# Moving two value and two key projections of part 0 among the query projections of a cross-attention kernel

**Trace summary.** One profiled execution on the slowest core, in us unless ns is written; L12 is line 12 of the kernel. 1 busy time (PEld: TensorE's weight loads), 2 busy tenths in 40 slices (PEclk: granted clock), 3 DMA queues, 4 the chain that ended last, 5 costly groups with the idle time before them and its releaser, 6 DMA issues. The chain is left out here.

```text
span 885.9 us, 14746 instructions; the slowest of 8 cores (877.1 to 885.9 us)
## 1 busy us (share of the span) xinstructions
PE 845.6 (95%) x4926; PEld 671.0 (76%) x4926; DVE 622.8 (70%) x1456; ACT 492.0 (56%) x1016; POOL 413.4 (47%) x446
## 2 busy tenths in 40 slices
PE   7878999999999999999999999999999999999997
PEld 6656777777787777777877777778777778777785
DVE  5675678888557788885577888865779787752443
ACT  3454177877342788773427887734277667631411
POOL 2346217777446277774462777734604432310012
PEclk9999999999999999999999999999999999999999
DMA  8614222223201223232012232320122331220720
GB/s 242 210 60 154 73 71 65 98 78 98 95 24 54 78 68 94 78 99 93 25 53 79 66 95 78 101 91 25 54 66 90 90 112 59 62 104 1 237 98 7
DMA packets 42203, 75.83 MB, mean 86 GB/s; under 512 B 4560, under 2 KB 16848, under 8 KB 41104
## 3 DMA queue, kind: packets, MB, share of 16 engines
q1 hardware_dynamic: 42128, 74.89, 27.5%
HBM read 64.26 MB, written 10.62 MB: 85 GB/s over the span
## 5 line engine op out<-in xcount | busy, mean ns | idle before, releaser
L998 DVE TENSOR_TENSOR x_pT_lo<-x_ps_pT,x_pT_hi 128x512 fp32r<-128x512 f32 x256 | 176.2, 688 | 78.1 <-ACT x_pT_hi L820 72.8
L820 ACT CAST x_pT_hi<-x_ps_pT 128x512 fp32r<-128x512 f32 x256 | 150.0, 586 | 114.4 <-PE x_ps_oT L655 104.0
L630 PE MATMUL x_ps_s<-x_kT_hi,x_q 128*128 128x512 f32 x496 | 207.3, 422 | 1.0 <-DVE x_max_new L982 0.6
L643 PE MATMUL x_ps_pT<-all_ident,all_p 128*128 128x128 f32 x1024 | 155.0, 274 | 5.4 <-DVE x_pT_lo L998 5.0
L643 PEld LDWEIGHTS x_ps_pT<-all_ident,all_p 128*128 128x128 f32 x1024 | 124.7, 140 | 45.2 <-DVE x_pT_lo L998 13.2
L805 ACT ACTIVATE all_p<-all_p,x_max_new 128x1024 f32<-128x1024 f32 x128 | 147.6, 1154 | 11.2 <-DVE x_max_new L982 11.2
L655 PE MATMUL x_ps_oT<-x_pT_hi,x_v_hi 128*128 128x512 f32 x256 | 121.7, 475 | 0.0
L630 PEld LDWEIGHTS x_ps_s<-x_kT_hi,x_q 128*128 128x128 f32 x496 | 93.8, 189 | 23.2 <-DVE x_max_new L982 3.4
L1173 POOL TENSOR_TENSOR x_tdelta<-x_tscale,x_tabs 128x512 bf16<-128x512 bf16 x48 | 58.0, 1208 | 96.2 <-DVE x_tscale L1004 95.6
L655 PE MATMUL x_ps_oT<-x_pT_lo,x_v_hi 128*128 128x512 f32 x256 | 101.2, 395 | 0.0
L982 DVE CUSTOM_DVE_ANT_0 all_p<-x_ps_s,all_mask,x_max_mid 128x512 f32<-128x512 f32 x120 | 88.8, 742 | 17.5 <-PE x_ps_s L630 17.5
(11 more groups left out here) (228 smaller groups left out, 1659.9 us busy)
## 6 DMA issues: line engine op xcount, KB each, us to landing
x_q<-q_dram SPq DMA_DIRECT2D x30, 512.0 KB, 4.4
all_tw<-in_ffn_w SPq DMA_DIRECT2D x48, 256.0 KB, 3.0
x_c_in<-in_context SPq DMA_DIRECT2D x32, 256.0 KB, 3.0
ternary_dram<-x_tr SPq DMA_DIRECT2D x48, 128.0 KB, 3.0
all_p<-in_Wq SPq DMA_DIRECT2D x4, 1024.0 KB, 13.8
q_dram<-x_q SPq DMA_DIRECT2D x8, 512.0 KB, 2.9
all_mask<-in_mask SPq DMA_DIRECT2D x8, 512.0 KB, 6.3
x_c_in<-in_Wo SPq DMA_DIRECT2D x8, 512.0 KB, 3.7
```

Of the source, the lines that this page charges most:

```text
L630: last = nc.tensor.matmul(s_banks[score_bank(rank)][:, :], q[:, unit % 2, a, r * P:(r + 1) * P], b[:, u // QT, c * BANK:(c + 1) * BANK], s ...
L643: last = nc.tensor.transpose(ps_pT[n % 2][:, r * P:(r + 1) * P], p[:, u % 2, r, e * P:(e + 1) * P], ident[:, :])
L820: nc.scalar.copy(pT_hi[:, n % 2, :], ps_pT[n % 2][:, :]).then_inc(pT_hi_done, 1)
L998: nc.vector.tensor_tensor(pT_lo[:, n % 2, :], ps_pT[n % 2][:, :], f32(pT_hi[:, n % 2, :]), ALU.subtract).then_inc(pT_lo_done, 1)
```

**Old kernel.**

| what | before |
|---|---|
| median of 3 runs | 887.62 us |
| the profiled execution, its own time | 887.71 us |
| its span (slowest core, number 6) | 885.9 us |
| spans of the 8 cores | 877.1 to 885.9 us |
| TensorE busy | 845.6 us, 95% of the span |
| VectorE, ScalarE, GpSimd busy | 622.8, 492.0, 413.4 us |
| TensorE busy in 50 to 60, 60 to 70, 70 to 80, 80 to 90 us | 6.53, 7.01, 9.74, 6.92 us |
| TensorE busy in 90 to 100, 100 to 110, 130 to 200 us | 10.00, 10.00, 70.00 us |
| one 128x512 matmul of V4: at 88.95 us, at 92.02 us | 0.63 us, 0.40 us |

**Task.**

```python
q = (hidden_states @ Wq + bq).reshape(b, s, NH, HD).transpose(0, 2, 1, 3)
k = (encoder_hidden_states @ Wk + bk).reshape(b, se, NKV, HD).transpose(0, 2, 1, 3)
v = (encoder_hidden_states @ Wv + bv).reshape(b, se, NKV, HD).transpose(0, 2, 1, 3)
...
q = _rmsnorm(q, qn_w)
k = _rmsnorm(k, kn_w)
scores = jnp.einsum('bhsd,bhed->bhse', q, k) * scale
scores = scores + attention_mask[:, None, :, :]
probs = jax.nn.softmax(scores.astype(jnp.float32), axis=-1).astype(q.dtype)
out = jnp.einsum('bhse,bhed->bhsd', probs, v)
...
x = x + _L0_xattn_ref(_layernorm(x, axis=-1), ctx_2048, mask_1xSxS2_ff0, ...)
x = x + _L0_attn_ref(_layernorm(x, axis=-1), ...)
x = x + _L0_ffn_ref(_layernorm(x, axis=-1), ...)
```

**Patch.** V3 and K4 of part 0 go up between the query projections. The parts of V and K that read the banks get words of their own there: R3 (split of the values) and F4 (VectorE's and GpSimd's part of K) stand further down the list than their projections. C6, K5, X3 and V4 stand among the last turned queries, and X4 behind the last one; they are taken out of the list that follows. X2 goes ahead of G0. For all other tiles F stands directly behind K and R behind V, as before. No operation is added or left out.

```diff
-    first = ("C0 M0 C1 K0 M1 K1 C2 V0 X0 L0 V1 X1 N0 K2 w0 D0 V2 C3 G0 X2 w1 G1 w2 K3 G2 Y0 C4 G3 Y1 w3 G4 Y2 G5 Y3 "
-             "C5 G6 Y4 G7 Y5 K4 Y6 V3 Y7 X3 I0")
+    first = ("C0 M0 C1 K0 M1 K1 C2 V0 X0 L0 V1 X1 N0 K2 w0 D0 V2 C3 X2 G0 w1 G1 w2 K3 G2 Y0 C4 G3 Y1 w3 V3 G4 Y2 G5 Y3 "
+             "C5 K4 G6 Y4 G7 R3 Y5 F4 C6 K5 Y6 X3 V4 Y7 X4 I0")
 
     output_weights = [6, 7, 10, 11, 14, 15, 18, 19, 24, 25, 28, 29, 40, 41, 44, 45]
-    late_first = ("C6 K5 X4 S0 V4 C7 S8 K6 X5 S1 V5 S9 K7 X6 S2 S10 V6 X7 S3 S11 S4 E0 S5 E1 S6 E2 S7 E3 V7 S12 T0 H0 "
+    late_first = ("S0 C7 S8 K6 X5 S1 V5 S9 K7 X6 S2 S10 V6 X7 S3 S11 S4 E0 S5 E1 S6 E2 S7 E3 V7 S12 T0 H0 "
                   "A0 S13 T1 H1 R7 B0")
...
                 order.append((word[0], part, int(word[1:])))
-                if word[0] == "V" and word != "V7" and not (word == "V0" and part >= 1):
+                if word[0] == "K" and not (word == "K4" and part == 0):
+                    order.append(("F", part, int(word[1:])))
+                if word[0] == "V" and word != "V7" and not (word == "V0" and part >= 1) \
+                        and not (word == "V3" and part == 0):
                     order.append(("R", part, int(word[1:])))
...
-                elif what == "K":
+                elif what == "F":
 
                     tile = part * ET + i
                     dve.wait_ge(k_ps, tile + 1)
...
-                elif what == "K":
+                elif what == "F":
                     tile = part * ET + i
                     pool.wait_ge(ssq_done, tile + 1)
```

**Outcome.** Change in run time: +0.76%.

The changed kernel takes 894.29 us (median of 4 runs, 893.19 to 895.32) against 887.92 us before (now of 4 runs, 887.47 to 888.56). The ratio is 1.0076, with a 95% interval of 1.0063 to 1.0088: slower by 6.4 us by the medians, by 6.7 us by the ratio. All medians here are of all runs, while the ratios leave out the executions in which a whole die ran at a lower clock, so the ratios are the ones to compare. The profiled execution has a span of 892.4 us, now on core 3.

A forecast was written before the change was run, and what follows sets the result against it. The prediction took TensorE to set the time, with only 50 to 100 us mattering. S1 at 99.3 to 100.0 instead of 96.34, a shift of 3.0 to 3.7 us carried to the end, gave 890.9 us, range 888.6 to 892.8.

The forecast's parts named there:

- V3 and K4 fill 4.1 us of pauses: TensorE ahead of the query projections: two pauses, 4.1 us together, are filled by V3 and K4, 2.8 us each.
- The 3.1 us pause ahead of X4 goes in its old form: TensorE ahead of X4: the 3.1 us pause in the profile before would also go in its old form.
- K5 starts no earlier than before, after 7.6 us of idling: TensorE behind Y5: it idles 7.6 us for F4's sums and starts K5 no earlier than before (80.84).
- F5 needs X3 by way of the scaling on GpSimd, and Y6, X3, R4 and Y7 queue behind it, so that the mask comes late: VectorE's queue behind K5: Y7's subtraction near 90.8, so the mask load is issued near 92.2 instead of 86.67.
- The lower clock behind the long pause adds 1.2 us: TensorE behind its wait ahead of K5: a lower granted clock adds about 1.2 us, and S0 starts near 92.
- The mask takes 7.06 us to its first use, or a little less: Mask load: first use 7.06 us after issue, putting S1 at 100.0, or 99.3 if it lands a little sooner.
- S1 started at 96.34, so the shift is 3.0 to 3.7 us: Score tile S1: at 99.3 to 100.0 instead of 96.34, a shift of 3.0 to 3.7 us.
- A shift of S1 reaches the end unchanged: From the first score tiles on: TensorE hardly pauses after 90 us, so their shift should reach the end unchanged.
- The mask as the last link: Ahead of S1: it waits for the mask's first use, so 92.2 + 7.06 + 0.75 = 100.0.

**Why the prediction was right in its direction and wrong in its size.**

I predicted 890.9 us (888.6 to 892.8), slower with a chance of 0.75. The kernel took 894.29, outside the range. In the list K and V with a number are projections of a key and a value tile, F is VectorE's and GpSimd's part of a K, X and Y turn a key and a query tile, S is a score tile. The last bias add is VectorE's on the last query projection; what is said to lie behind it is counted from its start, and a bare time from the start of the core's span. G0 is the first query projection; C, which splits a context tile, and R, which splits values, are the other two.

The main cause of the loss is the one forecast: K5 was put ahead of the last two turned queries while the four sums of squares of the tile before it (F4) still stood on VectorE behind the subtraction of Y5. TensorE stood still for 7.2 us on every core, and the last query, the mask's load behind it and score tile S1 all came late. With F4 and X3 moved up in the same order the wait shrank to 0.8 us, the mask was issued 9.4 us behind the last bias add in place of 17.5, and the kernel took 887.3 us.

Step by step:

- *V3 and K4 fill 4.1 us of pauses.* Right: both pauses were gone. But filling them is no gain by itself. With V3 and K4 moved up (and X2, as in the changed kernel) and K5 and V4 left in place the kernel took 887.1 us (ratio to the kernel before 0.9965, interval 0.9925 to 1.0006).
- *The 3.1 us pause ahead of X4 goes in its old form.* It was there on core 6 alone; the other seven cores paused there for 0.5 us at most.
- *K5 starts no earlier than before, after 7.6 us of idling.* Right: 7.2 us, and K5 started 5.6 us behind the last bias add on core 3, where it had started 5.5 us behind it on core 6 before.
- *F5 needs X3 by way of the scaling on GpSimd, and Y6, X3, R4 and Y7 queue behind it, so that the mask comes late.* Right, and nearly in size: I had the mask's issue 16.85 us behind the last bias add (92.2 less 75.35, the bias add's start on core 6), the median core measured 17.5.
- *The lower clock behind the long pause adds 1.2 us.* Too low. K5 took 4.85 us (78.22 to 83.07), where its 12 matmuls at the full clock take 2.8: 2.0 us more. The 128x512 matmuls there start 0.43 us apart, and 0.23 at the full clock; these are the levels of 1.2 and 2.4 GHz. The Trainium skill, "TensorE: Matmul & The Clock Gate", section "Wait — 56ns, not 53.3ns?", states 426.7 ns start to start for 512 columns at 1.2 GHz, with which the trace agrees, and 215.7 ns at 2.4 GHz, where the trace measures 230 and decides.
- *The mask takes 7.06 us to its first use, or a little less.* Too low: 7.6 us on the median core, up to 8.5. By these terms I had S1 24.0 to 24.7 us behind the last bias add; the median core measured 26.4.
- *S1 started at 96.34, so the shift is 3.0 to 3.7 us.* **This is the step that failed.** The 96.34 was that of core 6 alone, whose copy of Y7 had waited 4.1 us for a store that landed late, and whose value projection then ran at the lower clock. The other seven cores had S1 16.3 to 16.8 us behind the last bias add, that core 21.0. On the median core S1 came 26.4 - 16.5 = 9.9 us later behind the projections; less 2.0 us for the shorter projections that is 7.9 us, and the median span grew by 8.4.
- *A shift of S1 reaches the end unchanged.* Not wholly. From S1 to the end the slowest core took 792.9 us in place of 789.6, and the median core 790.4 in place of 789.5. Some 1.5 us of the slowest core's 3.4 lies right behind S1: after the 4.8 us pause V5 ran at the lower clock, and the next score tile followed 5.1 us behind S1 on five of the eight cores, where it had been 3.6. The rest isn't located; between cores this stretch varies from 787.3 to 792.9 us.
- *X2 ahead of G0* had no term in my sum. The projections became 2.0 us shorter (39.3 to 37.3 us on the median core), and 37.2 in the other kernels that have X2 there. 1.6 us of that is G0 at the full clock, on six of the eight cores.

The slowest core's S1 did come 3.1 us later (96.34 to 99.46), as forecast, but by luck. Counted from the last bias add, core 3 after had it 5.9 us later than core 6 before (26.9 for 21.0), and its last bias add came 2.8 us earlier (72.59 for 75.35), a term that my sum didn't have. The 3.4 us behind S1 make up the rest of the 6.5 us by which the slowest span grew.

The mask as the last link was right and could be priced. With its load issued earlier, the rest as changed, the pause ahead of S1 was gone and the kernel took 891.7 us; with F4 and X3 early as well, 882.5 us, a ratio of 0.9947 (0.9926 to 0.9967) to the kernel before. With F4 and X3 early and the mask left behind the last store, TensorE waited 3.2 to 5.4 us ahead of S1 for the mask, and the kernel only came back to its old time. V3 and K4 moved up without K5 and V4 behind them bring nothing for another reason, and not through the mask. They had filled TensorE's waits for the last turned queries. These stood open then, 5.7 us in all, K5 ran at the lower clock behind them, and S1 started 18.4 us behind the last bias add, on five of eight cores 0.8 to 2.2 us after the mask's first use was over.

**What to carry to other kernels.**

When work is moved ahead on one in-order engine, move what it needs on the other engines too: a projection moved up gained nothing here, as its bank was freed by an instruction that kept its old place. Follow the last link (here a load issued behind the last store) before counting a filled pause as gain, and ask what the moved work had been filling where it stood. And before a shift is reckoned from the slowest core, lay the same marks on all cores: a wait that only one of eight shows is no base to subtract from.

**What the runs showed of the hardware.**

- A 2.0 us pause of TensorE could cost most of its length once more behind it. In the kernel before, TensorE paused 2.03 us ahead of the first query projection, G0, on all 8 cores. On six of them 7 or 8 of the matmuls that followed started 0.43 us apart, the lower clock, and G0 took 4.3 to 4.5 us; on the other two it took 2.8 to 2.9. With X2 (0.66 us) in that pause it was split into 0.89 and 0.49 us, and G0 took 2.8 to 2.9 us on all 8 cores, in the changed kernel and in the four others that have X2 there. TensorE's timelines on core 3, before and then after:

```profile
36.47 0.50 PE L580 MATMUL x_ps_s<-x_v_hi,x_pT_hi 128*128 128x512 f32 x1 [2.03 <-DVE x_pT_lo L898]
...
38.40 0.63 PE L580 MATMUL x_ps_s<-x_v_hi,x_pT_hi 128*128 128x512 f32 x1
```

```profile
34.20 0.66 PE L614 MATMUL x_ps_turn<-all_ident,x_kn 128*128 128x128 f32 x4 [0.89 <-POOL x_kn L1136]
35.34 0.50 PE L583 MATMUL x_ps_s<-x_v_hi,x_pT_hi 128*128 128x512 f32 x1 [0.49 <-DVE x_pT_lo L901]
...
37.30 0.40 PE L583 MATMUL x_ps_s<-x_v_hi,x_pT_lo 128*128 128x512 f32 x1
```

  That the split pause is what kept the clock was not tried with nothing else changed.
- One load of 1 MB, the mask, took 6.5 to 8.5 us from issue to first use over the eight cores of one execution, and one store of 512 KB kept ScalarE, which writes the same buffer next, waiting 4.1 us on one core and 1.0 on another.
- Bringing the mask forward made the next wait visible at once: GpSimd's clearing of 128x4096 values, 3.5 us, for which VectorE's first masked score then waited 3.56 us on core 1. In the changed kernel it was over before the mask was there (90.34 to 93.86 us on core 3, the first use at 98.55).
